# Loading every stage's weights and constants, and filling its buffers, inside the normalization block before it

### What does this kernel compute?

```python
x = L0_attn_hidden_states                     # 8 x 512 x 128, float32
x = x + delta_rule_attention(layernorm(x))    # L0 attn: convolutions, delta rule, gated mix of four branches
x = x + fourier_mix(layernorm(x))             # L0 ffn
x = x + causal_attention(layernorm(x))        # L1 attn, 16 heads of 8
x = x + two_local_attention_layers(layernorm(x))  # L1 ffn: twice window attention and a GEGLU
x = x + linear_attention(layernorm(x))        # L2 attn
x = x + experts_32(layernorm(x))              # L2 ffn: 32 experts, top 4, and a shared one
x = x + rope_attention(layernorm(x))          # L3 attn, 16 heads of 8
x = x + experts_8(layernorm(x))               # L3 ffn: 8 experts, top 2
return x
```

### What does the change do?

`normalize` takes a list of loads, which the DMA queue issues during its block and waits for, and a list of fills, which GpSimd does one after the other. The stages allocate their buffers first and hand their loads and fills to it; their own loading blocks and waits are gone. The fills of `v`, `maskw` and `vo` go from VectorE to GpSimd. The loads of `gated_mix` go into `delta_scan`. Both layers of L1 ffn load all their weights (26 transfers) in the one normalization ahead of them. `l2_ffn` loads its expert selector in one transfer rather than four, each of which waited for the one before to be copied. `load_x` loads one constant, then the input by sequence, then the other constants.

```diff
-def normalize(nc, xT, xnT, c, name, eps, center=True):
+def normalize(nc, xT, xnT, c, name, eps, center=True, loads=(), fills=(), fills_first=False):
...
+        @block.sync
+        def _(sp):
+            if fills_first:
+                sp.wait_ge(filled, 1)
+            for dst, src in loads:
+                sp.dma_start(dst, src).then_inc(loaded, 16)
+            at_least(sp, loaded, 16 * len(loads))
...
+        @block.gpsimd
+        def _(pool):
+            for dst, value in fills:
+                pool.memset(dst, value)
+                pool.drain()
+            pool.sem_inc(filled, 1)
...
 def attention(nc, xT, xnT, c, t, name, wq, wk, wv, wo, causal, rope):
-    normalize(nc, xT, xnT, c, name + "n", EPS)
...
+        loads = [(w[n][:], src[n]) for n in projections] + [(wo_sb[:], wo)]
+        fills = [(v[:], 0.0)] + [(v[:, :, :, :, e, 2 * e + 1, :], 1.0) for e in range(2)] + [(kst[:], 1.0)]
...
+        normalize(nc, xT, xnT, c, name + "n", EPS, loads=loads, fills=fills)
...
-        with nc.Block() as block:
-            @block.sync
-            def _(sp):
...
-                sp.wait_ge(loaded, 16 * NLOAD)
-
-            @block.vector
-            def _(dve):
-                dve.memset(v[:], 0.0)
...
-            @block.gpsimd
-            def _(pool):
-                pool.memset(kst[:], 1.0)
-        clear(nc, ph.sems)
...
 def l2_ffn(nc, xT, xnT, c, t):
...
                 @block.gpsimd
                 def _(pool):
-                    pool.memset(zeros[:], 0.0).then_inc(zeroed, 1)
-                    pool.wait_ge(loaded, 16 * 8)
-                    pool.tensor_copy(wo[:], raw[:]).then_inc(reused, 1)
-                    for n in range(4):
-                        pool.wait_ge(loaded, 16 * (9 + n))
-                        pool.tensor_copy(sel[:, 4 * n:4 * n + 4, :], selF[:]).then_inc(reused, 1)
+                    pool.tensor_copy(wo[:], raw[:])
+                    pool.tensor_copy(sel[:], selF[:])
...
 def load_x(nc, xT, c, t):
...
-            for n in c:
+            sp.dma_start(c["ident"][:], t["ident"]).then_inc(ident_loaded, 16)
+            for b in range(NSEQ):
+                sp.dma_start(x[:, b * TPS:(b + 1) * TPS, :], t["L0_attn_hidden_states"][b].rearrange("(k p) d -> p k d", p=P)).then_inc(x_loaded[b], 16)
+            for n in ("mean", "center", "ones"):
                 sp.dma_start(c[n][:], t[n]).then_inc(loaded, 16)
-            sp.dma_start(x[:], t["L0_attn_hidden_states"].rearrange("b (k p) d -> p (b k) d", p=P)).then_inc(loaded, 16)
+            sp.wait_ge(loaded, 16 * 3)
...
-            pe.wait_ge(loaded, 16 * (len(c) + 1))
+            pe.wait_ge(ident_loaded, 16)
             for b in range(NSEQ):
+                pe.wait_ge(x_loaded[b], 16)
```

More of the change, by code:

```diff
@@ L74, in normalize @@
             ph.sem(n) for n in ("centered", "squared", "copied", "var_ready", "logged", "rstd_ready", "eps_set"))
+        loaded, filled = ph.sem("loaded"), ph.sem("filled")
         ctx.callback(clear, nc, ph.sems)
         block = ctx.enter_context(nc.Block())
+        @block.sync
[5 more added lines that the diff above has]
+            at_least(sp, loaded, 16 * len(loads))
         @block.tensor
@@ L160, in l0_attn @@
             beta = ph.sb("beta", [P, NSEQ * L0_N])
-            delta_inputs(nc, xnT, t, q, k, v, att, tt, beta, heads, tri)
-            short, long = ph.sb("short", [P, TOK]), ph.sb("long", [P, TOK])
+            w = short[:, 0:4 * P].rearrange("p (n d) -> p n d", n=4)
+            wt = long[:, 0:12 * P].rearrange("p (n k d) -> p n k d", n=3, k=4)
+            loads = [(w[:, n, :], t[f"L0_attn_{name}"]) for n, name in enumerate(("Wq", "Wk", "Wv", "Wb_wide"))]
+            loads += [(wt, t["L0_attn_taps"].unsqueeze(0).to_broadcast([P, 3, 4, P])), (heads[:], t["heads4"]), (tri[:], t["tri32"])]
+            normalize(nc, xT, xnT, c, "l0an", EPS, loads=loads)
+            delta_inputs(nc, xnT, w, wt, q, k, v, att, tt, beta, heads, tri)
             delta_inverse(nc, tt, t, v, short, long)
             delta_chunks(nc, q, k, v, att, tt, beta, heads, tri)
-            delta_scan(nc, q, k, att, tt, heads)
-            gated_mix(nc, xT, xnT, t, (short, long, k, v), (q, att, tt))
+            mixing = {n: ph.sb(n, [P, P]) for n in ("w1a", "w1b", "Wo")}
+            mixing.update({n: ph.sb(n, [P, 1]) for n in ("b1", "b2p", "temp", "onorm")})
+            mixing["w2p"] = ph.sb("w2p", [P, L0_C])
+            delta_scan(nc, q, k, att, tt, heads, [(x[:], t[f"L0_attn_{n}"]) for n, x in mixing.items()])
+            gated_mix(nc, xT, xnT, mixing, (short, long, k, v), (q, att, tt))
 L0_H, L0_C = 4, 32
@@ L186, in diagonal, with delta_inputs @@
                                 heads[:].unsqueeze(1).unsqueeze(3).to_broadcast([P, n, L0_H, L0_C]), ALU.mult)
-def delta_inputs(nc, xnT, t, q, k, v, att, tt, beta, heads, tri):
+def delta_inputs(nc, xnT, w, wt, q, k, v, att, tt, beta, heads, tri):
     H, C, N, TAPS = L0_H, L0_C, L0_N, 4
@@ L212, in delta_inputs @@
         with nc.Block() as block:
[L213 to L218, removed]
             @block.vector
@@ L596, in _, with delta_scan @@
                     take_k(at - 1)
-def delta_scan(nc, q, o, bs, ms, heads):
+def delta_scan(nc, q, o, bs, ms, heads, loads):
     H, C, N = L0_H, L0_C, L0_N
@@ L614, in delta_scan, with _ @@
         wide = lambda n, b: s[:, n % 2, b:min(b + 4, NSEQ), :].rearrange("p b d -> p (b d)")
+        loaded = ph.sem("loaded")
         ctx.callback(clear, nc, ph.sems)
         block = ctx.enter_context(nc.Block())
+        @block.sync
+        def _(sp):
+            for dst, src in loads:
+                sp.dma_start(dst, src).then_inc(loaded, 16)
+            sp.wait_ge(loaded, 16 * len(loads))
         @block.gpsimd
@@ L655, in _, with gated_mix @@
                 dve.tensor_tensor(at(o, n), at(o, n), of_all(ps_o, n), ALU.add).then_inc(o_taken, 1)
-def gated_mix(nc, xT, xnT, t, branches, spare):
+def gated_mix(nc, xT, xnT, mixing, branches, spare):
     H, C, N = L0_H, L0_C, L0_N
@@ L665, in gated_mix @@
         ph = Phase(nc, ctx, "l0g")
-        w1a, w1b, w2, wo = ph.sb("w1a", [P, P]), ph.sb("w1b", [P, P]), ph.sb("w2", [P, C]), ph.sb("wo", [P, P])
-        b1, b2, temp, onorm, eps = (ph.sb(n, [P, 1]) for n in ("b1", "b2", "temp", "onorm", "eps"))
+        w1a, w1b, w2, wo, b1, b2, temp, onorm = (mixing[n] for n in ("w1a", "w1b", "w2p", "Wo", "b1", "b2p", "temp", "onorm"))
+        eps = ph.sb("eps", [P, 1])
         xc, sq, ab = (x[:, 0:4 * SEQ].rearrange("p (x s) -> p x s", x=4) for x in spare)
@@ L686, in gated_mix @@
         with nc.Block() as block:
[L687 to L692, removed]
             @block.scalar
             def _(act):
-                act.wait_ge(loaded, 16 * 8)
                 act.activation(temp[:], temp[:], ACT.Exp, scale=-1.0).then_inc(temp_ready, 1)
@@ L950, in l0_ffn @@
         gt, ht, m = (ph.sb(n, [P, P]) for n in ("gt", "ht", "m"))
+        normalize(nc, xT, xnT, c, "l0fn", EPS, loads=(
+            (wr[:], t["L0_ffn_w_freq_real"]), (wi[:], t["L0_ffn_w_freq_imag"]), (cs[:], t["dft"][0]), (sn[:], t["dft"][1]), (csd[:], t["dft"][2]),
+            (snd[:], t["dft"][3]), (snn[:], t["dft"][4]), (bias[:], t["L0_ffn_bias"].unsqueeze(1))))
         ps_m = ph.ps("psm", [P, 2, P])
         ps_y = ph.ps("psy", [P, 2, SEQ])
-        loaded, gh_ready, gh_copied, m_ready, m_copied, y_ready, x_done = (
-            ph.sem(n) for n in ("loaded", "gh_ready", "gh_copied", "m_ready", "m_copied", "y_ready", "x_done"))
+        gh_ready, gh_copied, m_ready, m_copied, y_ready, x_done = (
+            ph.sem(n) for n in ("gh_ready", "gh_copied", "m_ready", "m_copied", "y_ready", "x_done"))
         ctx.callback(clear, nc, ph.sems)
         block = ctx.enter_context(nc.Block())
[L958 to L963, removed]
         @block.tensor
         def _(pe):
-            pe.wait_ge(loaded, 16 * 8)
             pe.matmul(ps_m[:, 0, :], wr[:], cs[:], start=True, stop=False)
@@ L1063, in attention @@
         max_scratch = nc.dram_tensor(f"{name}_max_scratch", (2, H, MAXROWS, SEQ), BF16, kind="Internal").ap()
+        src = {"q": wq, "k": wk, "v": wv}
+        if rope:
+            src.update(qs=t["L3_attn_w_paired"][:, 2, :], ks=t["L3_attn_w_paired"][:, 3, :])
+        loads = [(w[n][:], src[n]) for n in projections] + [(wo_sb[:], wo)]
+        fills = [(v[:], 0.0)] + [(v[:, :, :, :, e, 2 * e + 1, :], 1.0) for e in range(2)] + [(kst[:], 1.0)]
+        if rope:
+            loads += [(cos[:], t["rope8"][0]), (sin[:], t["rope8"][1])]
+        if causal:
+            loads.append((maskw[:, SEQ - P:], t["causal"][0]))
+            fills.append((maskw[:, 0:SEQ - P], 0.0))
+        normalize(nc, xT, xnT, c, name + "n", EPS, loads=loads, fills=fills)
         ps_m, ps_o = ph.ps("psm", [P, SEQ]), ph.ps("pso", [P, SEQ])
         ps_a, ps_s = ph.ps("psa", [P, RING, SEQ]), ph.ps("pss", [P, RING, SEQ])
-        (loaded, filled, emptied, full_ready, full_taken, v_ready, parts_ready, parts_stored, a_ready, a_taken,
```

(106 more changed lines are left out.)

54 lines of the change are left out of this document (9 added, 45 removed).

### What did one profiled run look like?

One profiled execution on the slowest core, in us unless ns is written; L12 is line 12 of the kernel. 1 busy time (PEld: TensorE's weight loads), 2 busy tenths in 40 slices (PEclk: granted clock), 3 DMA queues, 4 the chain that ended last, 5 costly groups with the idle time before them and its releaser, 6 DMA issues. The chain is left out here.

```text
span 3700.3 us, 48438 instructions
## 1 busy us (share of the span) xinstructions
PE 2800.3 (76%) x15580; PEld 1353.5 (37%) x15668; DVE 2064.8 (56%) x3806; ACT 1807.5 (49%) x3830; POOL 1136.9 (31%) x1089
## 2 busy tenths in 40 slices
PE   6878843568887788767888775659997698886787
PEld 3578811212222444432444433334442122222433
DVE  3663377357672566523666424455554488863577
ACT  5617465415566566643666544412223067776222
POOL 0150343124331788702888401150001422300000
PEclk8988966758798899978999888859998589998799
DMA  1041000042210000000000000000000322200000
GB/s 38 22 85 14 3 0 0 9 78 53 54 28 13 8 2 2 1 7 19 2 2 1 8 0 5 0 27 1 0 0 10 51 53 53 53 3 1 22 0 23
DMA packets 87307, 69.65 MB, mean 19 GB/s; under 512 B 42936, under 2 KB 80592, under 8 KB 86832
## 3 DMA queue, kind: packets, MB, share of 16 engines
q1 hardware_dynamic: 87088, 66.93, 9.0%
HBM read 47.51 MB, written 19.40 MB: 18 GB/s over the span
## 5 line engine op out<-in xcount | busy, mean ns | idle before, releaser
L1276 DVE TENSOR_REDUCE l3a_mx<-l3a_psa 128x1 f32<-128x512 f32 x512 | 320.3, 683 | 110.1 <-PE l3a_psa L1125 106.4
L1215 ACT ACTIVATE l3a_pt<-l3a_pss 128x512 f32<-128x512 f32 x512 | 270.4, 601 | 94.4 <-PE l3a_pss L1135 91.0
L1273 DVE CUSTOM_DVE_ANT_0 l1a_psa<-l1a_psa,l1a_maskw 128x384 f32<-128x384 f32 (+3 forms) x512 | 238.4, 519 | 126.2 <-PE l1a_psa L1125 124.4
L2142 PE MATMUL l1l_psm<-l1l_w,l1l_h 128*128 128x512 f32 x512 | 261.7, 636 | 35.2 <-POOLq L2359 33.7
L1215 ACT ACTIVATE l1a_pt<-l1a_pss 128x256 f32<-128x256 f32 (+3 forms) x512 | 189.8, 446 | 151.8 <-PE l1a_pss L1135 148.7
L2244 ACT ACTIVATE l1l_p<-l1l_pss,l1l_bias,l1l_rn 128x128 f32<-128x128 f32 x512 | 227.5, 454 | 34.2 <-DVE l1l_bias L2313 16.9
L1710 ACT ACTIVATE l2fx_sg<-l2fx_psa 128x512 f32<-128x512 f32 (+1 forms) x136 | 81.1, 597 | 242.1 <-PE l2fx_psa L1655 235.1
L2366 POOL TENSOR_TENSOR l1l_rn<-l1l_ss,l1l_half 128x16 f32<-128x16 f32 x64 | 187.1, 2924 | 10.0 <-issue 9.4
L2378 POOL TENSOR_TENSOR l1l_turnable<-l1l_prod 128x256 f32<-128x256 f32 x256 | 180.2, 725 | 30.8 <-issue 30.6
L2293 DVE TENSOR_REDUCE l1l_ss<-l1l_sq 128x8 f32<-128x512 f32 x128 | 87.4, 686 | 156.8 <-ACT l1l_sq L2227 156.5
L1125 PE MATMUL l3a_psa<-l3a_kst,l3a_qst 48*128 48x512 bf16 x512 | 145.4, 423 | 32.0 <-DMA l3a_kst<-l3a_scratch 25.3
(11 more groups left out here) (531 smaller groups left out, 6417.3 us busy)
## 6 DMA issues: line engine op xcount, KB each, us to landing
l1a_scratch<-l1a_parts SPq DMA_DIRECT2D x8, 768.0 KB, 3.4
l1a_qst<-l1a_scratch SPq DMA_DIRECT2D x96, 64.0 KB
l1a_kst<-l1a_scratch SPq DMA_DIRECT2D x96, 64.0 KB
l3a_scratch<-l3a_parts SPq DMA_DIRECT2D x8, 768.0 KB, 3.5
l3a_qst<-l3a_scratch SPq DMA_DIRECT2D x96, 64.0 KB
l3a_kst<-l3a_scratch SPq DMA_DIRECT2D x96, 64.0 KB
l0t_w<-in_L_attn_toeplitz SPq DMA_DIRECT2D x32, 80.0 KB, 2.1
l_a_scratch<-l0d_tt SPq DMA_DIRECT2D x1, 2048.0 KB, 6.3
```

Of the source, the lines that this page charges most:

```text
L1215: act.activation(pt[:, n % NPT, g, q_from(kt):SEQ], ps_s[:, (n * G + g) % RING, q_from(kt):SEQ], ACT.Exp, scale=SCALE).then_inc(exped, 1)
L1273: dve.tensor_tensor_reduce(ps_a[:, (n * G + g) % RING, 0:wd], ps_a[:, (n * G + g) % RING, 0:wd], maskw[:, SEQ - wd:], 1.0, -3e38, ALU.add, ...
L1276: dve.tensor_reduce(of, ps_a[:, (n * G + g) % RING, 0:wd], AX.X, ALU.max).then_inc(a_taken, 1)
L2142: mm = pe.matmul(ps, h[:, b % 2, first:first + P], w[:, part * INNER:(part + 1) * INNER], start=True, stop=True)
```

### How fast was the old version?

| what | value |
|---|---|
| time, median of 3 runs | 3706.32 us (3698.08 to 3710.34) |
| the profiled execution's own time | 3702.03 us |
| its span in the profile | 3700.3 us |
| mean granted clock of TensorE | 0.866 |
| busy: PE / VectorE (DVE) | 2800.3 us (76%) / 2064.8 us (56%) |
| busy: ScalarE (ACT) / GpSimd (POOL) | 1807.5 us (49%) / 1136.9 us (31%) |
| DMA | 69.65 MB, mean 19 GB/s |

### What happened to the run time?

Faster: a run takes 2.3% less time than it did.

The kernel after takes 3620.69 us (median of 4 runs, 3609.19 to 3628.49) against 3708.33 us (median of 4 runs, 3698.08 to 3725.36) for the kernel before, measured beside it. The ratio is 0.9766, with a 95% interval of 0.9734 to 0.9798: 2.3% faster, 87 us, and by the interval 75 to 99 us.

The account below looks back on a forecast made before the run. No engine was taken as the bound: all stand still at stage seams until the last load and fill. The seam gains sum to 87 us, with a few lost: 3706 - 85 = 3621 us, range 3604 to 3642.

Parts of the forecast that it names:

- L1 attention, fill of `kst`: L1 attention's start: of 11.7 us between the normalization's last multiply and the first matmul, 10 us go.
- L3 attention, the same: L3 attention's start: the same fill as in L1 attention, so 20 us for the two together.
- L3 ffn, loads: L3 ffn's start: a 12.3 us wait for loads goes, less about 1 for the block's end: 11 us.
- L0 attention, loads and a small block: L0 attention's start: the 6.1 us wait and about 3 of the small block before it go: 9 us.
- input, by sequence: Input: transposes start when the first sequence lands, the last arrives after some 11 us; of the 12.8 us wait, 6 gained.
- The step that decides whether such a sum may be taken: Normalizations: about 23 us, more than the fills (about 16 us on GpSimd alone) or a stage's loads now beside them.
- Two microseconds were held back: Normalizations: a few us lost to 26 loads and GpSimd's fills stretching one; sum 87 us, 85 taken off 3706.
- The step on the block's end: L1 attention's start: about 1.5 us of the 11.7 is the block's end, which stays.
- The step on L2 ffn's gate block: L2 ffn's gate block: GpSimd ends about 18 us earlier, VectorE, moved about 9, sets the end; experts start 15 us earlier.
- The way to the other side that was named: Whole kernel: TensorE's clock falls from 0.866 to 0.84, costing about 87 us, time about 3710; chance of slower 0.02.

### Why was the prediction right?

The main cause of the measured outcome, 87 us less, is that loads and fills which stood alone between two stages now run beside the normalization. It is shown by putting them back in time and not in place: with the loads and fills still in the normalization's block, but waited for before its first matmul, the kernel took 3703.74 us, a ratio of 1.0002 (0.9982 to 1.0023) to the kernel before. With the loads alone waited for it took 3688.99 us, so of what the overlap hides some 70 us are loads and some 17 to 21 are fills (87 less 70; 21 by the waits of the two attentions). That what it hides is just the gain is partly chance: some 10 us of the gain came outside the normalizations by the traces (6 from the input loaded by sequence, 4 from the loads of `gated_mix`, which run beside the scan before it), and no run isolates these; in turn, the loads and fills of the kernel after, when waited for, cost more than those of the kernel before did.

The forecast was 3621 us from a gain of 85, in a range of 3604 to 3642; measured were 3620.69 us and a gain of 87. That the two times agree within 1 us is luck, since the four runs spread over 19 us. The steps themselves hold, seam by seam, as the traces before and after show them (from the last operation of the normalization, or of the stage, to the first of the next):

| seam | forecast, us | before, us | after, us | gained, us |
|---|---|---|---|---|
| L1 attention, fill of `kst` | 10 | 11.7 | 0.7 | 11 |
| L3 attention, the same | 10 | 13.0 | 1.3 | 12 |
| L3 ffn, loads | 11 | 12.3 | 1.0 | 11 |
| L0 attention, loads and a small block | 9 | 9.7 | 0.7 | 9 |
| input, by sequence (start of the first normalization) | 6 | 19.7 | 13.1 to 14.0 | 6 |
| L2 ffn, multiplies to experts | 15 | 78.2 | 62.0 | 16 |
| L0 ffn, loads | 6 | 7.2 | 0.7 | 7 |
| L2 attention, loads | 6 | 7.1 | 0.8 | 6 |
| `gated_mix`, loads | 4 | 7.1 | 3.1 | 4 |
| two window attentions | 5 | 12.0 and 12.3 | 9.8 and 9.4 | 5 |
| two GEGLUs (wait of the next normalization) | 5 | 7.6 | 3.2 | 4 |

The column sums to 91 to 92 us against 87 measured, well inside the interval of 75 to 99.

The step that decides whether such a sum may be taken is the one that said that the normalization has room: about 23 us long, with about 16 us of fills and the loads beside it. It held. In L1 attention the fills end 9.0 us before the normalization does, and L1 ffn's 26 loads take 17.5 us and land 8 us before it does. The Trainium skill has it so in "DMA: Bandwidth & Descriptors", section "Rules for kernel authors": issue the DMA early, compute, and wait late, and its fixed cost overlaps. The trace agrees: where the next stage's first work came 7 to 13 us after the normalization, with a load or a fill to wait for, it now comes 0.6 to 1.3 us after it; in the window attentions other preparation still stands there.

Two microseconds were held back for normalizations stretched by the 26 loads and the fills. The size was about right, the reason was not. The nine normalizations outside the GEGLUs, from their first instruction to the start of the last multiply, sum to 210.9 us in the trace before and to 214.7, 213.8 and 212.3 us in three traces with the overlap. But they sum to 214.8 us as well where the loads and fills are waited for first, so that nothing runs beside them, and to 217.8 us where the loads are waited for and only the fills run beside them. So what runs beside them isn't the reason. The normalization of L1 ffn, which has no fills, shows it for the loads (windows from its first instruction to the end of its last multiply: length, busy time of PE, PE's weight loads, VectorE, ScalarE and GpSimd, granted clock, DMA share, GB/s), in the kernel before, with no load beside it, and in two executions of the kernel after, with 26:

```profile
1174.57:1197.51 22.94, 14.04 (x32) 5.92 (x32) 9.93 (x13) 19.61 (x25) 0.00 (x0) 0.92 0.00 0
```

```profile
1157.60:1183.33 25.73, 16.83 (x32) 7.00 (x32) 9.94 (x13) 19.62 (x25) 0.00 (x0) 0.77 0.51 159
```

```profile
1148.70:1171.62 22.92, 14.04 (x32) 5.92 (x32) 9.91 (x13) 19.61 (x25) 0.00 (x0) 0.91 0.58 178
```

With 26 loads beside it it takes 22.92 us at a granted clock of 0.91, as without them, and 25.73 at 0.77. Why the clock is granted lower in some executions stays open, and for the fills there is no such pair at one clock.

The seams' 91 to 92 us and the measured 87 leave some 5 us. The longer normalizations account for 1.4 to 3.8 of these; the rest, inside the interval, no run places. The step on the block's end was too careful: 1.5 us were left standing for it, and 0.7 to 1.3 us are what it takes at the two attentions.

The step on L2 ffn's gate block was the one where a wait taken away hands the end to another engine. It said that GpSimd, freed of four selector loads in turn, ends some 18 us earlier and that VectorE, moved by 9 us, then sets the end, for 15. Measured were 16.2 us, with VectorE last by 3.4 us. With the four selector loads put back alone GpSimd was last again, by 7.0 us, and the experts started 7.0 us later.

The way to the other side that was named, a granted clock that falls from 0.866 to 0.84 once the pauses are gone, did not come: it was 0.867 to 0.872 in the four runs of the kernel after, and 0.860 to 0.869 in 19 runs of the kernel before.

### What carries over to other kernels?

Add up, at each seam of two stages, the time from the last operation of one to the first of the next: where loads or fills end it, all of it lies on the path, whatever the shares of busy time say, and nearly all comes back if the block before has a free DMA queue, a free engine for the fills and more time than they need. Check that room first, by durations, and check which engine ends the block once the wait is gone. To show that overlap is the cause, leave everything in place and wait for it early: the time that returns is what the overlap hides in the kernel as it now stands. That needn't be what the kernel before paid for the same loads and fills, so read the seams before and after as well.

### What did the runs show of the hardware?

- One cast of GpSimd, 128x512, takes 0.61 us alone and 8.82 us while VectorE's scan of 96x4096 runs, in the traces before and after alike; in the trace after it ends at 2426.07, 0.4 us after the scan (2425.66):

```profile
2416.22 9.44 DVE L1953 TENSOR_TENSOR_SCAN l2g_maskT<-l2g_maskT,l2g_zeros 96x4096 f32<-96x4096 f32 x1
2417.25 8.82 POOL L1892 CAST l2f_xparts<-l2g_left 128x512 bf16<-128x512 f32 x1
```

  The Trainium skill has this in "SBUF — State Buffer", section "Who interferes with whom": a VectorE instruction with two SBUF inputs contends with a GpSimd instruction that reads SBUF, and not with one that only writes it. The trace agrees with the first half: the scan reads two SBUF tiles, and the cast reads one. The second half no run here shows: the fill of `kst`, which only writes, takes 10.34 us in the kernel where VectorE waits for it and beside VectorE's work, but that work is copies out of PSUM; the multiplies with two SBUF inputs start at 693.75, after the fill's end at 688.83.
- The end of a block, a semaphore reset and a barrier and the start of the next block together took 0.6 to 1.4 us at the ends of the normalizations in the trace after.
- The same code, L1 attention from its first score matmul on, took 403.7 to 419.9 us in six executions of five kernels, at granted clocks of 0.80 to 0.74 and longer where the clock was lower: a spread of 16 us, nearly a fifth of the gain under study. One trace of the kernel before and one of the kernel after would have read as a loss of 16 us there; the kernel with only the selector put back took as long as the kernel before.
